# Seeding a value bias from ScalarE, and four tiles of exponentials summed on TensorE instead of two

### Which function is being tuned?

```python
Q = proj(q, Wq, bq)
K = proj(k, Wk, bk)
V = proj(v, Wv, bv)          # x @ W.T + bias
scores = jnp.einsum('bqd,bkd->bqk', Q, K) / jnp.sqrt(hd)
attn = jax.nn.softmax(scores, axis=0)     # over all 8 x 16 batches and heads
res = jnp.einsum('bqk,bkd->bqd', attn, V)
```

### What was edited?

The value bias is loaded to all 128 partitions, later than before, into a part of `late`. For value tiles 3 to 7, ScalarE copies it into the bank after it has copied out the bank's previous tile, and TensorE accumulates onto that with four matmuls in place of five. `PE_SUMS` goes from 2 to 4. The order of the calls on TensorE and VectorE follows the same loops as before.

```diff
-PE_SUMS = 2
+PE_SUMS = 4
...
+        bias_v = late[:, 3072 + KC * T:3072 + KC * T + D]
...
-        bias_v = sb("bias_v", [1, D])
...
-            sp.dma_start(bias_v[:, :], t["bias_v"]).then_inc(params_in, 16)
...
             first_phase(NKV - 1)
 
+            sp.wait_ge(group_done, GROUPS * 2 * NKV)
+            sp.dma_start(bias_v, t["bias_v"].partition_broadcast(P)).then_inc(params_in, 16)
             sp.wait_ge(w_ready, NT * NKV)
...
+            def seed_bias(b):
+
+                i = 16 + b
+                wait(act, proj2_copied, i - 2)
+                nc.scalar.activation(banks[i % 3], bias_v, ACT.Copy).then_inc(bias_seeded, 1)
...
             def copy_v2(b):
                 copy_proj2(16 + b, v2[:, b, :])
+                if b + 3 < NB:
+                    seed_bias(b + 3)
...
             def values(b):
                 i = 16 + b
-                wait(pe, proj2_copied, i - 2)
-                nc.tensor.matmul(banks[i % 3], ones[0:1, :], bias_v[:, :], start=True, stop=False)
+                first = b < 3
+                if first:
+                    wait(pe, proj2_copied, i - 2)
+                    nc.tensor.matmul(banks[i % 3], ones[0:1, :], bias_v[0:1, :], start=True, stop=False)
+                else:
+                    wait(pe, bias_seeded, b - 2)
                 for g in range(KC):
                     mm = nc.tensor.matmul(banks[i % 3], ctx_t[:, g, b * P:(b + 1) * P], wv2[:, g, :],
-                                          start=False, stop=(g == KC - 1))
+                                          start=False, stop=not first or g == KC - 1, skip_group_check=not first)
                 mm.then_inc(proj2_done, 1)
```

More of the change, by code:

```diff
@@ L307, in build @@
         part_summed = sem("part_summed")
+        bias_seeded = sem("bias_seeded")
         sum2_folded = sem("sum2_folded")
@@ L1663, in lay_out @@
     a["bias_qk"] = np.concatenate([i["L0_xattn_bq"].reshape(KC, P).T, i["L0_xattn_bk"].reshape(KC, P).T], axis=1)
-    a["bias_v"] = i["L0_xattn_bv"].reshape(1, D)
+    a["bias_v"] = i["L0_xattn_bv"]
     a["w_main"] = by_chunk(i["L0_ffn_weight"].T)
```

### What did one profiled run look like?

One profiled execution on the slowest core, in us unless ns is written; L12 is line 12 of the kernel. 1 busy time (PEld: TensorE's weight loads), 2 busy tenths in 40 slices (PEclk: granted clock), 3 DMA queues, 4 the chain that ended last, 5 costly groups with the idle time before them and its releaser, 6 DMA issues. The chain is left out here.

```text
span 729.5 us, 10970 instructions
## 1 busy us (share of the span) xinstructions
PE 660.2 (90%) x3297; PEld 448.2 (61%) x3298; DVE 556.2 (76%) x864; ACT 452.6 (62%) x1252; POOL 433.6 (59%) x379
## 2 busy tenths in 40 slices
PE   3579989999999999999999999978999889969994
PEld 2355867777778677677677777754554443348541
DVE  5756989899899898898898989955360359998446
ACT  2248859769788797796986976966233555412100
POOL 3759778888988988987998898852220000012002
PEclk9989999999999999999999999999999999979997
DMA  8344651441351242243144123130010000020003
GB/s 291 95 133 123 195 151 44 116 131 41 96 140 44 76 147 54 69 135 86 44 122 110 45 73 87 38 138 0 1 57 1 1 1 1 0 91 2 0 1 115
DMA packets 29469, 56.46 MB, mean 77 GB/s; under 512 B 4705, under 2 KB 4961, under 8 KB 28898
## 3 DMA queue, kind: packets, MB, share of 16 engines
q1 hardware_dynamic: 29410, 55.76, 26.9%
HBM read 32.67 MB, written 2.10 MB: 48 GB/s over the span
## 5 line engine op out<-in xcount | busy, mean ns | idle before, releaser
L943 DVE SCALAR_TENSOR_TENSOR arena<-ps,arena 128x512 f32<-128x512 f32 x288 | 213.5, 746 | 42.3 <-PE ps L1250 28.7
L1250 PE MATMUL ps<-x_hi,w_sb 128*128 128x512 f32 x384 | 176.1, 459 | 27.8 <-DVE x_lo L925 19.4
L971 DVE SCALAR_TENSOR_TENSOR y<-ps,arena,y 128x512 f32<-128x512 f32 x192 | 138.3, 742 | 28.8 <-PE ps L1309 28.7
L1250 PE MATMUL ps<-x_lo,w_sb 128*128 128x512 f32 x384 | 152.6, 397 | 0.0
L668 ACT ACTIVATE arena<-ps,arena 128x512 f32<-128x512 f32 x96 | 67.6, 704 | 98.7 <-PE ps L1250 88.2
L1309 PE MATMUL ps<-heads_hi,wo_sb 128*128 128x512 f32 x256 | 115.4, 451 | 7.3 <-DVE arena L943 3.0
L558 POOL TENSOR_TENSOR y<-arena,y 128x512 f32<-128x512 f32 x64 | 82.2, 1285 | 63.6 <-ACT arena L718 60.4
L540 POOL TENSOR_TENSOR arena<-arena,consts 128x512 f32<-128x512 f32 x80 | 103.5, 1294 | 27.2 <-DMA arena<-arena 25.6
L1250 PEld LDWEIGHTS ps<-x_hi,w_sb 128*128 128x128 f32 x384 | 73.3, 191 | 70.5 <-issue 34.0
L534 POOL TENSOR_TENSOR arena<-arena,consts 128x512 f32<-128x512 f32 x80 | 104.0, 1300 | 7.8 <-DVE arena L943 7.2
L550 POOL TENSOR_TENSOR arena<-arena 128x512 f32<-128x512 f32 x80 | 103.4, 1293 | 5.8
(11 more groups left out here) (117 smaller groups left out, 948.1 us busy)
## 6 DMA issues: line engine op xcount, KB each, us to landing
arena<-arena SPq DMA_DIRECT2D x160, 128.0 KB, 2.3
arena<-in_qkv SPq DMA_DIRECT2D x48, 256.0 KB, 3.7
arena<-in_o SPq DMA_DIRECT2D x32, 256.0 KB, 3.8
arena<-in_x_t SPq DMA_DIRECT2D x8, 256.0 KB, 5.6
y<-in_x SPq DMA_DIRECT2D x4, 512.0 KB, 4.2
arena<-in_ctx_t SPq DMA_DIRECT2D x4, 512.0 KB, 5.8
out<-y SPq DMA_DIRECT2D x8, 256.0 KB, 2.2
arena<-in_wk SPq DMA_DIRECT2D x1, 1024.0 KB, 5.9
```

What stands on the lines that cost most here:

```text
L943: nc.vector.scalar_tensor_tensor(acc, product_bank(f"G{KC * c + g}"), scale_of(p // 2, c, g), acc, ALU.mult, ALU.add).then_inc(dve_scaled, 1)
L971: nc.vector.scalar_tensor_tensor(dst, by_tile(out_bank(p, u)), out_scale_of(p // 2, u), dst, ALU.mult, ALU.add).then_inc(out_added, 1)
L1250: mm = nc.tensor.matmul(product_bank(f"G{u}"), w_sb[:, c, g, :], part[:, g, half * HALF:(half + 1) * HALF], start=(k == 0), stop=(k == 1))
```

### How fast was the old version?

| | us |
|---|---|
| median of 3 runs | 731.64 (731.45 to 732.0) |
| profiled execution, own time | 731.3 |
| its span | 729.5 |
| TensorE / VectorE / ScalarE busy in the span | 660.2 / 556.2 / 452.6 |
| TensorE, VectorE, ScalarE busy from 610 to 630 us | 20.0, 20.0, 13.1 |
| one shift, one addition of a 128 x 2048 block on VectorE, mean | 2.28, 2.28 |
| one exponential of a block on ScalarE, mean | 1.91 |
| one copy of a value tile from PSUM on ScalarE, mean | 0.59 |
| granted TensorE clock, 600 to 640 us, and 640 to 645 us | 1.00, and 0.78 |

### Did it help?

Run time went up by 0.82%.

| | kernel before | changed kernel |
|---|---|---|
| median, us (12 runs each) | 732.24 | 737.53 |
| ratio to the kernel before | | 1.0082, 95% interval 1.0057 to 1.0107 |
| span of the profiled execution, us | 729.5 | 734.2 |
| first shift on VectorE starts at, us | 604.55 | 603.95 |
| weighing starts at, us | 638.87 | 643.95 |

The change costs time, by less than 1%, with an interval that excludes a ratio of 1. In the profiled executions all of the loss lies between VectorE's first shift and its first weighing: that stretch is 40.00 - 34.32 = 5.68 us longer. What comes before it and after it moved by 0.6 and 0.4 us, the other way.

A forecast was written before the change was run, and what follows sets the result against it. VectorE was taken to set the pace, but to wait for TensorE's fourth sum at 636.6 us, so weighing starts at 644.6 us, 5.7 us later, and all behind it shifts whole. Forecast 737.4 us, range 735.6 to 738.8.

The forecast's parts named there:

- eight pieces of 3.44 us each on TensorE: On TensorE from 609.12 us: value tiles 3 to 6 and four sums, ending at 636.6 us; VectorE waits for the fourth.
- nothing between TensorE's fold and the weighing would shrink from 7.9 us: On VectorE: fold of TensorE's sum to first weighing stays 7.9 us, so weighing starts at 644.6 us, 5.7 us later.
- five biases fewer give TensorE 6.2 us and two sums more take 6.9 us: On TensorE: biases of 1.05 to 1.24 us go, sums of 3.44 us come; its end moves little.
- The two removed additions: On VectorE: two of five additions removed, 2.2 us each, all on the path, by themselves worth 4.4 us.
- the seeds come ahead of need: On ScalarE: five seeds, priced like its 0.58 us copies, are done before they are needed.
- the broadcast load of the bias costs nothing: In the transfers: the bias load sits behind transfers that are done long before use.
- all that follows shifts whole: After the first weighing: everything is chained to it and shifts whole with its 5.7 us delay.
- The way to be faster that the prediction named: TensorE's sums arrive sooner than reckoned and VectorE's two saved additions count in full: 727.2 us; chance of faster 0.03.

### Why was the prediction right, and where a term was off?

The main cause of the measured outcome: with four tiles of exponentials summed on TensorE, the fourth sum stands there behind value tile 6, and VectorE, whose program folds that sum ahead of its own last addition and fold, waits 8.75 us for it. VectorE's first weighing comes 40.00 us after its first shift instead of 34.32, and the kernel takes 737.53 us instead of 732.24. With all of the change kept and only VectorE's last addition and fold put ahead of that wait, the stretch from first shift to weighing was 34.19 us and the kernel took 732.59 us, against 731.82 us for the kernel before beside it.

- The prediction had the fourth sum ready at 636.6 us, behind eight pieces of 3.44 us each on TensorE, and the weighing 5.7 us later than before. This mechanism held. The sum was ready at 636.1 us in a stretch that began 0.6 us earlier, each piece took 3.43 or 3.44 us, and the stretch from first shift to weighing grew by 5.68 us. The prediction's own sum, 636.6 + 7.9 us, gives 644.5 us for the weighing and not the 644.6 us that it wrote.
- The forecast of 737.4 us is closer to the measured 737.53 us than the noise warrants, and that part is luck. It starts from 731.64 us, the median of three executions of the kernel before; the median of twelve is 732.24 us. The medians differ by 5.29 us, 0.4 us less than forecast, and the interval of the ratio reaches from 4.2 to 7.8 us.
- The step that nothing between TensorE's fold and the weighing would shrink from 7.9 us held: it took 643.95 - 636.10 = 7.85 us.
- The step that five biases fewer give TensorE 6.2 us and two sums more take 6.9 us, so that its end hardly moves, held: ScalarE copied the last value tile at 639.50 us before and at 639.53 us after; against the first shift, that is 0.63 us later.
- The two removed additions were priced at 4.4 us by themselves, and that was too much. VectorE reached the fold 26.43 us after its first shift before, and was ready for it after 23.40 us, 3.0 us sooner. Most of the missing 1.4 us is an addition that waited 1.20 us for an exponential of ScalarE. The prediction also had VectorE ready near 628.5 us and idle for 8 us. No row gives 628.5 us, and 4.4 us off the fold at 630.98 us would be 626.6 us. It was ready at 627.35 us and idled 8.75 us. The forecast time did not hang on this, because TensorE's sum came later still.
- The step that the seeds come ahead of need held for TensorE only. It looked at who reads the seed and not at what stands behind it in ScalarE's list. With the seeds and only two sums, VectorE waited 0.86 us for an exponential, and weighing came 0.90 us later than before. With four sums and no seeds, the addition that waits 1.20 us in the changed kernel started without a wait. In the changed kernel this wait was hidden in the 8.75 us, so the forecast time did not suffer.
- The step that the broadcast load of the bias costs nothing agrees with the runs: with the load, the seeds and only two sums the kernel took 731.7 us, the kernel before beside it 731.82.
- The step that all that follows shifts whole held: from weighing to the end it took 90.25 us, before 90.63.
- The two halves are not to be priced apart. Four sums with the bias matmuls kept made the stretch 45.03 us (742.11 us in all), so beside four sums the seeds are worth 5.03 us; beside two sums they cost 0.90 us, because there TensorE's saving turns into idle time, 8.94 us ahead of the first attend, and VectorE waits 0.86 us for ScalarE.
- The way to be faster that the prediction named, TensorE's sums arriving in time and both additions counting in full for 727.2 us, did not come about. With all sums put ahead of value tile 5 VectorE still waited 3.57 us at the fold, and the kernel took 731.43 us, level with the kernel before.

### What carries over to other kernels?

Here, moving work from one full engine to another moved the wait with it. Before such a move, add up the receiving engine's list, in program order, to the moment at which the giver needs the result, not only its total. Where an engine must wait for another's partial result, put everything that does not need that result ahead of the wait; here an addition and a fold put ahead of the wait gave back 5.81 us of the 40.00 us between first shift and weighing. A small instruction slipped into a third engine's list (here seeds of 0.60 us on ScalarE) can delay what stands behind it, so ask who reads that.

### What did the runs show of the hardware?

TensorE's granted clock differed where the code did not. In the run that put the second to fourth sum right behind value tile 4, value tile 0, which stands ahead of that edit, took 5.33 us at 0.66 of full speed, with the list ahead of it the same as in the changed kernel, where it took 3.63 us at 1.00 (2.4 GHz); 0.66 is a mean over a stretch partly at the lower level, 1.2 GHz, as the tile's first weight loads took 0.33 us and its last 0.19 us.

Windows of the changed kernel, and below of the run that put VectorE's last addition and fold ahead of its wait, in this order: stretch, its length, busy time and instructions of TensorE's matmuls, of its weight loads, of VectorE, ScalarE and GpSimd, then granted clock, DMA share, GB/s:

```profile
640.00:645.00 5.00, 0.00 (x0) 0.00 (x0) 4.90 (x4) 0.13 (x1) 0.00 (x0) 0.69 0.85 317
645.00:650.00 5.00, 3.43 (x61) 2.89 (x64) 5.00 (x3) 0.60 (x1) 0.00 (x0) 0.50 0.03 10
```

```profile
645.00:650.00 5.00, 2.75 (x68) 2.08 (x68) 5.00 (x3) 1.80 (x3) 0.00 (x0) 1.00 0.72 281
```

After 6.86 us without a matmul the changed kernel made its first two attends at 0.50 of full speed (1.2 GHz), in 1.94 and 1.93 us. In the other run, where TensorE had idled 1.04 us ahead of the first and 1.07 us ahead of the second, they ran at 1.00 (2.4 GHz) and took 1.08 us each. The gap just ahead does not settle it: in the kernel before, the first attend took 1.08 us behind 1.80 us of idle time, and the second, behind 1.07 us, took 1.93 us. It mattered little: from weighing to the end, the six profiled executions took 89.27 to 90.63 us. The two whose first two attends both took 1.08 us were the shortest, 89.27 and 89.29 us, and the longest was that of the kernel before.
